# A Mamba block with a mixture of experts: other units of the loop for the next block's preparation

**Profile.** The page is one execution under the profiler, slowest core; times in us unless marked ns, Lnnn a source line. Parts: engine busy times, 40 slices in busy tenths (PEclk is TensorE's granted clock), DMA queues, the critical chain, the costliest instruction groups (busy, mean ns, idle before and its releaser), DMA issues.

```text
span 4401.6 us, 54242 instructions
## 1 busy us (share of the span) xinstructions
PE 3777.9 (86%) x13386; PEld 1900.8 (43%) x13386; DVE 3716.9 (84%) x4111; ACT 3082.9 (70%) x4793; POOL 3628.4 (82%) x1676
## 2 busy tenths in 40 slices
PE   5888888888888888888888888888888988888989
PEld 2444444444434434444444444344343444434456
DVE  6798988979889898988989898898988889898851
ACT  4777767677677767777677776777777776777753
POOL 4888888988888888888889888898888888888840
PEclk8899998989899889989889998998989988898999
DMA  5354444535445363453635444453544545354450
GB/s 144 101 131 110 120 116 120 140 101 136 106 107 144 103 153 101 116 130 97 150 105 139 103 111 123 124 139 104 133 108 115 124 113 143 101 128 118 105 174 5
DMA packets 210633, 521.88 MB, mean 119 GB/s; under 512 B 45914, under 2 KB 73186, under 8 KB 210116
## 3 DMA queue, kind: packets, MB, share of 16 engines
q1 hardware_dynamic: 209860, 516.58, 46.2%
q10 hardware_dynamic: 384, 1.05, 0.1%
HBM read 235.26 MB, written 11.67 MB: 56 GB/s over the span
## 4 chain that ended last, share of the span: by engine, by line
PE 45%; DVE 21%; issue 18%; ACT 11%; SPq 2%; DMA 1%; DVEq 1%; POOL 0%; ACTq 0%; POOLq 0%
PE bank L482 13%; PE bank L473 13%; DVE ring L916 11%; PE ybank L455 5%; PE bank L517 3%; PE bank L427 2%; PE bank L419 2%; DVE bank L878 2%; ACT dA L722 2%; DVE ring L899 2%; SPq L1234 2%; DVE acc L944 2%; ACT g L735 1%; PE bank L436 1%; PE bank L465 1%
## 5 line engine op out<-in xcount | busy, mean ns | idle before, releaser
L916 DVE TENSOR_TENSOR_SCAN ring<-dA,h,ring 128x512 f32<-128x512 f32 x2048 | 2485.1, 1265 | 461.3 <-ACT dA L722 437.8
L1126 POOL TENSOR_TENSOR ring<-ring,BC 128x1024 f32<-128x1024 f32 x1024 | 2218.3, 2183 | 518.0 <-DVE ring L916 517.8
L722 ACT ACTIVATE dA<-rep,Asc 128x512 f32<-128x512 f32 x2051 | 1364.5, 686 | 640.1 <-DVE ring L916 595.7
L1114 POOL TENSOR_TENSOR ring<-rep,BC 128x2048 f32<-128x2048 f32 x289 | 1310.2, 4534 | 66.4 <-DMA BC<-bc_rows 49.6
L482 PE MATMUL bank<-w2b,g 128*128 128x256 f32 x4128 | 1111.8, 430 | 161.7 <-ACT g L735 67.2
L473 PE MATMUL bank<-tT,w1b 128*128 128x512 f32 x2064 | 1041.5, 646 | 115.7 <-DVE u L881 57.7
L482 PEld LDWEIGHTS bank<-w2b,g 128*128 128x128 f32 x4128 | 879.2, 218 | 494.2 <-issue 261.4
L473 PEld LDWEIGHTS bank<-tT,w1b 128*128 128x128 f32 x2064 | 392.6, 203 | 745.9 <-issue 612.7
L455 PE MATMUL ybank<-ring,sel 128*32 128x512 f32 x4096 | 612.3, 645 | 101.3 <-DVE zs L925 61.7
L729 ACT ACTIVATE g<-bank,b 128x512 f32<-128x512 f32 x532 | 353.9, 683 | 383.6 <-PE bank L473 382.3
L899 DVE TENSOR_TENSOR ring<-rep,bank 128x2048 f32<-128x2048 f32 x225 | 509.0, 2262 | 10.6 <-DMA rep<-dd 10.6
(11 more groups left out here) (124 smaller groups left out, 2461.0 us busy)
## 6 DMA issues: line engine op xcount, KB each, us to landing
rep<-dd SPq DMA_DIRECT2D x2056, 128.0 KB, 2.3
BC<-bc_rows SPq DMA_DIRECT2D x268, 256.0 KB, 7.4
w1b<-in_w SPq DMA_DIRECT2D x129, 512.0 KB, 4.1
w2b<-in_w SPq DMA_DIRECT2D x129, 512.0 KB, 3.5
xln<-in_x SPq DMA_DIRECT2D x18, 512.0 KB, 5.9
out<-acc SPq DMA_DIRECT2D x18, 512.0 KB, 5.7
x<-in_x SPq DMA_DIRECT2D x17, 512.0 KB, 6.7
ring<-in_w SPq DMA_DIRECT2D x10, 512.0 KB, 10.7
```

Source lines behind the costliest of these rows:

```text
L722: act.activation(dA[DA_BANK[i]][:, :], rep[:, un // UG % 2, jj, 0, :], ACT.Exp, scale=Asc[:, a:a + 1]).then_inc(dA_done, 1)
L916: dve.tensor_tensor_scan(s, dA[DA_BANK[i]][:, :], s, h[:, k, i:i + 1], ALU.mult, ALU.add).then_inc(scan_done, 1)
L1114: pool.tensor_tensor(states(pu, 0, N4), rep[:, un // UG % 2, :, 1, :], row, ALU.mult).then_inc(b_pool, 1)
L1126: pool.tensor_tensor(products(pu, 2 * half, 2), states(pu, 2 * half, 2), row, ALU.mult).then_inc(hc_done, 1)
```

**Timings so far.**

| what | value |
|---|---|
| device time, median of 3 | 4405.99 us (4399.65 to 4410.66) |
| the profiled execution | 4403.42 us, its span 4401.6 us, mean granted clock 0.905 |
| busy share | PE 86%, DVE 84%, POOL 82%, ACT 70% |
| DVE idle ahead of its scans (L916) | 461.3 us, of which 437.8 us ended by the decay (L722) |
| one DVE scan, 2048 in all | 1265 ns |
| one GELU (L735); one ACT table load of it | 1911 ns; 1283 ns |
| PE idle ahead of L473, ended by DVE's convolution (L881) | 57.7 us |
| PE idle ahead of L419, ended by DVE's convolution (L881) | 45.6 us |
| one block in mid-run, from one copy of the gate's logits (L969) to the next | 2223.63 to 2480.87 us |

**Computes.**

```python
xz = jnp.einsum('bld,ed->bel', layernorm(hidden_states), in_proj_w)
x, z = jnp.split(xz, 2, axis=1)
x = _silu(_causal_conv1d(x, conv_w, conv_b))
# for each of two branches:
dbl = jnp.einsum('bdl,kd->bkl', x, xp_w)
dt, Bm, Cm = jnp.split(dbl, [DT_RANK, DT_RANK + D_STATE], axis=1)
delta = softplus(jnp.einsum('brl,dr->bdl', dt, dtp_w) + delta_bias)
h = exp(delta * A) * h + delta * x * Bm          # scan over the tokens
y = (h * Cm).sum(states) + D * x
# both branches:
out = jnp.einsum('bdl,od->blo', (y1 - y2) * _silu(z), out_proj_w)
# experts, on t = rmsnorm(layernorm(x + out)):
acc = acc + c[:, None] * (gelu(tokens @ W1.T + B1) @ W2.T + B2)
```

**Change tried.** The constants that assign units change; no instruction is added or left out. The hn transposes go from unit 10 to 8, the x blocks from 11, 12, 15 and 16 to 10, 12, 16 and 20, the SiLU of u from 18 to 22, the x projection from 19 to 23, and the softplus groups (3, 0) and (3, 1) from units 15 and 22 to 18 and 19. What `place_loop` gives out follows from these.

```diff
-LN_AT, XLN_AT, HN_AT = 0, 3, 10
-X_AT = (11, 12, 15, 16)
+LN_AT, XLN_AT, HN_AT = 0, 3, 8
+X_AT = (10, 12, 16, 20)
 LOAD_AT = 15
-SILU_AT, XP_AT = 18, 19
-DT_AT = {2: (1, 0), 7: (1, 1), 10: (2, 0), 14: (2, 1), 15: (3, 0), 22: (3, 1), 26: (0, 0), 30: (0, 1)}
+SILU_AT, XP_AT = 22, 23
+DT_AT = {2: (1, 0), 7: (1, 1), 10: (2, 0), 14: (2, 1), 18: (3, 0), 19: (3, 1), 26: (0, 0), 30: (0, 1)}
```

**After the run.** Run time went up by 1.9%.

| | before | after |
|---|---|---|
| device time, median | 4407.17 us (4399.65 to 4410.66) | 4490.18 us (4476.48 to 4497.27) |
| ratio, 95% interval | | 1.0188 (1.0167 to 1.0209) |
| the profiled execution, its span | 4403.42 us, 4401.6 us | 4486.51 us, 4484.7 us |
| mean granted clock of TensorE | 0.905 | 0.882 |

The account below looks back on a forecast made before the run. VectorE was taken to bound the loop, with only its idle time changing: 6.3 us saved less 3.9 us lost, net 2.4 us per block, times 16 blocks 38 us, so 4368 us, range 4315 to 4425.

Parts of the forecast that it names:

- VectorE's waits for the decays decide, the work stays the same: In the loop, VectorE runs scans without a break except where ScalarE's decay comes late; only its idle time can change.
- With the x blocks spread out, unit 12 saves 1.7 and unit 17 saves 1.3: VectorE's waits of 1.73 us in unit 12 and 2.29 us in unit 17 were to fall by 1.7 and 1.3.
- The wait of unit 14 shrinks by 2.1: VectorE's wait of 4.44 us in unit 14 was to lose 2.1; a GELU with two table loads keeps the rest.
- The transposes in unit 8 cost 2.2, in unit 10: Two groups of hn transposes, 1.12 us each, enter unit 8 and push unit 9's GELU by 2.2 us into unit 10's wait.
- The wait of unit 13 shrinks by 1.2: VectorE's wait of 2.33 us in unit 13 was to lose 1.2 us per block.
- The x projection costs 1.0, the fourth x block 0.7: Projection ahead of the first layers of units 24 and 25: 1.0 us; x block in unit 20 delaying unit 21's GELU: 0.7.
- the forecast of 2.4 saved: Net saving in VectorE's idle time per block: 6.3 us saved against 3.9 us lost, over 16 blocks 38 us.
- The prediction's strongest way to the slower side: Transposes hold ScalarE in unit 8, moved x block and projection each cost 2 us, unit 14's wait stays: 4440 us.
- the rival cause: From the experiments: TensorE's lower granted clock throughout, 0.882 against 0.905, 93 us more busy time, makes the loss; no chance given.

**Why the prediction was wrong.**

The main cause of the 83 us lies in the PSUM banks that two pieces of work use in their new order, not in the new units by themselves. (A PSUM bank takes TensorE's results until another engine has read them; a unit is one of the 32 steps of a block's schedule.) The prediction reasoned about units and took it that spread-out x blocks would hold fewer banks at once. But the banks are given out by `place_loop`, from estimates of when each tile frees its bank. To both groups of hn transposes it gave bank 1 before and after the change; in unit 8 they stand on it between a first-layer group and the next B tile, ahead of ScalarE's decays. For a first-layer group of unit 13 its choice changed, to a bank that is freed later. With two of the estimates moved (hn by 0.05 unit, b2 by 0.1) and every unit left as the change has it, the kernel took 4390.55 us against 4402.96 us before, ratio 0.9971 (0.9958 to 0.9983). Each estimate alone left ratios of 1.0097 and 1.0098 where the change had 1.0188. In the kernel before the same two edits would change no bank, by the code of `place_loop`, so they are no gain that lay ready without the change.

Step by step, in us of VectorE's idle time per block (the decays are ScalarE's exponentials that VectorE's scans wait for):

- *VectorE's waits for the decays decide, the work stays the same.* Right: its busy time is 3716.9 us before and 3719.1 after over the whole run, its idle time 30.19 and 35.54 a block.
- *With the x blocks spread out, unit 12 saves 1.7 and unit 17 saves 1.3.* Right in size: 1.8, and 1.5 with unit 18. (In the kernel before, moving only the transposes out of unit 10 also removed the wait of unit 12, so that saving is not shown to be the x block's.)
- *The wait of unit 14 shrinks by 2.1, as TensorE no longer stands for a bank that a convolution holds.* This is the step that failed worst: the idle time of units 14 and 15 grew by 2.4, a miss of 4.5. The second first-layer group of unit 13 was given the bank of the second b2 product instead of that of the second x block. VectorE frees that bank last, after the convolution and the two b2 additions; TensorE waited 3.96 us for it instead of 2.76, the GELU of unit 13 came that much later, and the matmuls behind it took 6.52 us at a granted clock of 0.56, where the next such group took 3.72 at 1.00. With the b2 estimate alone moved, the wait was 2.85 us and units 14 and 15 fell to 4.29, just below the 4.62 of before. Even with both estimates moved, TensorE waited 2.76 us there and these units came to 4.18, a saving of 0.4: the bank of the kernel before was held by the second x block, and the change left that block in unit 12.
- *The transposes in unit 8 cost 2.2, in unit 10.* Mis-sized: 4.2, in units 9 and 10. The step priced the two groups at 1.12 us each, and they needed only 0.66 each; what it left out is that four tiles in a row are on the same bank, so that TensorE and ScalarE took turns on it, 1.33 us a turn (2272.25 to 2273.58), with ScalarE's decays waiting behind both copies. The kernel before shows this hand-over already, in unit 10, where TensorE waited 2.56 us between the two groups for ScalarE's copy. With the hn estimate alone moved, both groups went in one run of 1.09 us and units 9 and 10 fell from 7.40 to 4.38.
- *The wait of unit 13 shrinks by 1.2.* It shrank by 0.2. The b2 products of unit 12 waited 1.20 us for the bank of the first x block, and the eight first-layer matmuls behind them took 5.40 us where such a group takes 3.70 in unit 9 with the hn estimate moved. The first x block was out of ScalarE's way but still held a bank. The second, still in unit 12, has its copies ahead of the decays as before; no run parts the two.
- *The x projection costs 1.0, the fourth x block 0.7.* Right in their sum, not singly: 1.55 (unit 26) and 0.2 (units 21 and 22).

The two misses in units 9, 10, 14 and 15 come to 6.5 us a block (2.0 and 4.5), and the forecast of 2.4 saved against 5.35 lost is off by 7.75; the rest is unit 13 and smaller waits. With both estimates moved VectorE's idle time was 29.32 us a block against 30.19 before, so the change with its banks put right is worth about 0.9 us a block and not 2.4 (12.4 us in all, 4402.96 - 4390.55).

The prediction's strongest way to the slower side had ScalarE held in unit 8 and the wait of unit 14 staying. ScalarE was held there, and unit 14 did not only stay but grew; of the two full waits of 2 us that it priced at a moved x block and the projection, only 1.55 us came, in unit 26. It gave the slower side 19 in 100 and priced this way at 4440 us.

The unit of the transposes cannot be blamed alone either. In the kernel before, moving only them to unit 8, with every bank as it was, cost 55 us (4456.84 against 4402.06): on this bank the unit matters, and on another bank most of the price goes. In the changed kernel, moving only them back to unit 10 regained little (ratio 1.0151, where the change had 1.0188): there they meet the first x block on the same bank, and unit 11 waits 3.48 us instead of 0.21. With the transposes and the first x block both back, the kernel took 4404.10 us, ratio 1.0003 (0.9994 to 1.0013): the rest of the change (third and fourth x block, SiLU, x projection, two softplus groups) is neutral.

The lower clock was the rival cause. The mean granted clock fell from 0.905 to 0.882 and TensorE's busy time rose by 92.9 us (3870.8 - 3777.9), near the loss itself. But with both bank estimates moved the clock was only 0.887, TensorE was still 57.8 us longer busy than before, and the kernel was faster. The clock can make a wait dearer, as the 6.52 us above show; it did not by itself set the time.

The Trainium skill, "Perfetto Trace Analysis", section "Optimizing Tensor Performance", advises that independent matmul groups rotate through different PSUM banks, so that the emptying of one overlaps the matmuls of the next. This case's traces agree: on one bank TensorE could go on only 2.66 us after the first group of transposes began (2272.25 to 2274.91); on two banks the next group began after 1.03 us (2241.94 to 2242.97).

**What to carry to other kernels.**

Where buffers are given out by a planner that works from estimates, moving work also moves its buffers: print the assignment before and after, and look which tiles share a bank in turn, before pricing a move by its instructions. A bank that was harmless in one unit can be dear in another. Here ties between estimates are decided by index, and a shift of 0.05 or 0.1 unit in one estimate was worth about 1% of the kernel. Booking the bounding engine's idle time to the units of the schedule finds the two places that matter in a sum of many small moves.

**What the runs showed of the hardware.**

TensorE's busy time is not a measure of its work: the same 13386 matmuls took 3777.9, 3870.8 and 3835.7 us in three of these kernels. In the kernel before, four matmuls of an x block took 1.88 us without a wait ahead of them (granted clock 1.00 in that stretch, the 2.4 GHz level), and 3.66 us after 3.55 us of waiting (0.53, almost all at the 1.2 GHz level). The Trainium skill, "TensorE: Matmul & The Clock Gate", section "What's actually happening", says that the clock is halved in idleness and freed by activity, between 1.2 and 2.4 GHz; the factor of 1.95 (3.66 / 1.88) agrees.
